# Attention kernel on eight cores: first slices loaded in other pieces, and the first projection's passes in another order

## The edit

The host lays x transposed and Wq transposed out as one row per partition and cuts it in five pieces. In columns of 4 bytes, a slice being 512 of x and then 512 of Wq, piece 0 is x and Wq's left half of slice 0; piece 1 is Wq's right half of slice 0 and the left half of x of slice 1; piece 2 is the rest of slice 1; pieces 3 and 4 are slices 2 and 3. In all slices ScalarE now rounds the left half of x and the right half of Wq, and VectorE the right half of x and, in two parts, the left half of Wq. VectorE makes the low part of Wq in two halves. TensorE's passes are reordered in all slices, in the last one too. One matmul pair on noise ahead of the first product is left out (10 becomes 9).

```diff
-WARM_FLAT, WARM_UP = 2, 10
-SHARED_SLICES = 2
+WARM_FLAT, WARM_UP = 2, 9
+FRONT = (768, 512, 768, 1024, 1024)
+FRONT_AT = [sum(FRONT[:k]) for k in range(len(FRONT))]
...
-            xw_s = sb("xw_s", [C, ROWS + D], F32, early)
-            xt_s, wq_s = xw_s[:, :, 0:ROWS], xw_s[:, :, ROWS:]
+            xw_s = sb("xw_s", [C * (ROWS + D)], F32, early)
+            slices = xw_s[:].rearrange("p (c n) -> p c n", c=C)
+            xt_s, wq_s = slices[:, :, 0:ROWS], slices[:, :, ROWS:]
...
-            for c in range(C):
-                sp.dma_start(xw_s[:, c], xw[c]).then_inc(xw_in[c], 16)
+            for k, (at, n) in enumerate(zip(FRONT_AT, FRONT)):
+                src = xw[P * at:P * (at + n)].rearrange("(p n) -> p n", p=P)
+                sp.dma_start(xw_s[:, at:at + n], src).then_inc(front_in[k], 16)
...
+            def high_high(c, o):
+                return pe.matmul(bank[:, 4 + o], wq_h[:, c, cols(o)], xt_h[:, c], start=c == 0, stop=False,
+                                 skip_group_check=True)
+            def high_low(c, o):
+                return pe.matmul(bank[:, 4 + o], wq_l[:, c, cols(o)], xt_h[:, c], start=False, stop=c == C - 1,
+                                 skip_group_check=True)
+            def low_high(c, o):
+                return pe.matmul(bank[:, 4 + o], wq_h[:, c, cols(o)], xt_l[:, c], start=False, stop=False,
+                                 skip_group_check=True)
             for c in range(C):
+                pe.wait_ge(xt_left, c + 1)
+                pe.wait_ge(xt_right, c + 1)
+                pe.wait_ge(wq_first, c + 1)
+                high_high(c, 0)
+                pe.wait_ge(wq_second, c + 1)
+                high_high(c, 1)
+                if c == 0:
+                    pe.wait_ge(wq_lo_left, c + 1)
+                    for o in (0, 1):
+                        high_low(c, o)
+                pe.wait_ge(wq_right, c + 1)
+                for o in (2, 3):
+                    high_high(c, o)
+                pe.wait_ge(xt_lo, c + 1)
                 if c < C - 1:
...
+                    for o in range(C):
+                        low_high(c, o)
+                    if c > 0:
+                        pe.wait_ge(wq_lo_left, c + 1)
+                        for o in (0, 1):
+                            high_low(c, o)
+                    pe.wait_ge(wq_lo_right, c + 1)
+                    for o in (2, 3):
+                        high_low(c, o)
                 else:
-                    pe.wait_ge(xt_lo, c + 1)
-                    pe.wait_ge(wq_lo, c + 1)
                     for o in range(C):
-                        times(bank[:, 4 + o], (wq_h[:, c, cols(o)], wq_l[:, c, cols(o)]), (xt_h[:, c], xt_l[:, c]),
-                              False, True).then_inc(q_done, 1)
+                        low_high(c, o)
+                        if o == 0:
+                            pe.wait_ge(wq_lo_left, c + 1)
+                        elif o == 2:
+                            pe.wait_ge(wq_lo_right, c + 1)
+                        high_low(c, o).then_inc(q_done, 1)
...
+            round_x_left(0, 0)
+            round_wq_right(0, 1)
+            round_x_left(1, 1)
+            round_wq_right(1, 2)
+            for c in (2, 3):
+                round_x_left(c, c + 1)
+                round_wq_right(c, c + 1)
...
+            for c, k in enumerate((0, 2, 3, 4)):
+                dve.wait_ge(front_in[k], 16)
+                dve.tensor_copy(xt_h[:, c, HALVES[1]], xt_s[:, c, HALVES[1]]).then_inc(xt_right, 1)
+                dve.tensor_copy(wq_h[:, c, 0:P], wq_s[:, c, 0:P]).then_inc(wq_first, 1)
+                dve.tensor_copy(wq_h[:, c, P:2 * P], wq_s[:, c, P:2 * P]).then_inc(wq_second, 1)
+                if c == 0:
+                    lower_wq_left(c)
+                    lower_x(c)
+                else:
+                    lower_x(c)
+                    lower_wq_left(c)
+                dve.wait_ge(wq_right, c + 1)
+                right = HALVES[1]
+                minus_hi(wq_l[:, c, right], wq_s[:, c, right], wq_h[:, c, right]).then_inc(wq_lo_right, 1)
```

More of the change, by code:

```diff
@@ L143, in gnn_attention @@
         t_s = sb("t_s", [KT, ROWS])
-        xw_in = [sem(f"xw_in{c}") for c in range(C)]
+        front_in = [sem(f"front_in{k}") for k in range(len(FRONT))]
         wk_in = [sem(f"wk_in{c}") for c in range(C)]
@@ L151, in gnn_attention @@
         out_stored = sem("out_stored")
-        xt_hi, xt_right, xt_lo = sem("xt_hi"), sem("xt_right"), sem("xt_lo")
-        wq_first, wq_hi, wq_lo = sem("wq_first"), sem("wq_hi"), sem("wq_lo")
+        xt_left, xt_right, xt_lo = sem("xt_left"), sem("xt_right"), sem("xt_lo")
+        wq_first, wq_second, wq_right = sem("wq_first"), sem("wq_second"), sem("wq_right")
+        wq_lo_left, wq_lo_right = sem("wq_lo_left"), sem("wq_lo_right")
         wk_hi, wk_lo = sem("wk_hi"), sem("wk_lo")
@@ L274, in _ @@
                 if c < C - 1:
[L275 to L278, removed]
                     for o in range(C):
[L280 to L283, removed]
@@ L284, in _ @@
-                    pe.wait_ge(xt_lo, c + 1)
-                    for o in range(C):
-                        pe.matmul(bank[:, 4 + o], wq_h[:, c, cols(o)], xt_l[:, c], start=False, stop=False,
-                                  skip_group_check=True)
-                    pe.wait_ge(wq_lo, c + 1)
[L289 to L295, removed]
-                        times(bank[:, 4 + o], (wq_h[:, c, cols(o)], wq_l[:, c, cols(o)]), (xt_h[:, c], xt_l[:, c]),
-                              False, True).then_inc(q_done, 1)
+                        low_high(c, o)
@@ L405, in seed, with round_x_left, round_wq_right @@
                                ACT.Copy).then_inc(seeded, 1)
[L407 to L410, removed]
+            def round_x_left(c, k):
+                act.wait_ge(front_in[k], 16)
+                act.activation(xt_h[:, c, HALVES[0]], xt_s[:, c, HALVES[0]], ACT.Copy).then_inc(xt_left, 1)
+            def round_wq_right(c, k):
+                act.wait_ge(front_in[k], 16)
+                act.activation(wq_h[:, c, HALVES[1]], wq_s[:, c, HALVES[1]], ACT.Copy).then_inc(wq_right, 1)
+            round_x_left(0, 0)
[5 more added lines that the diff above has]
+                round_wq_right(c, c + 1)
             def round_wk(o):
@@ L542, in split_pieces, with lower_x, lower_wq_left @@
                 minus_hi(lo_part[:, two], raw[k][:, two], hi_part[:, two]).then_inc(piece_lo, 1)
[L544 to L553, removed]
-                else:
[L555 to L559, removed]
+            def lower_x(c):
+                dve.wait_ge(xt_left, c + 1)
+                dve.wait_ge(xt_right, c + 1)
+                minus_hi(xt_l[:, c], xt_s[:, c], xt_h[:, c]).then_inc(xt_lo, 1)
+            def lower_wq_left(c):
+                dve.wait_ge(wq_first, c + 1)
+                dve.wait_ge(wq_second, c + 1)
+                left = HALVES[0]
+                minus_hi(wq_l[:, c, left], wq_s[:, c, left], wq_h[:, c, left]).then_inc(wq_lo_left, 1)
+            for c, k in enumerate((0, 2, 3, 4)):
[6 more added lines that the diff above has]
+                    lower_x(c)
+                else:
+                    lower_x(c)
[3 more added lines that the diff above has]
+                minus_hi(wq_l[:, c, right], wq_s[:, c, right], wq_h[:, c, right]).then_inc(wq_lo_right, 1)
             dve.wait_ge(bias_in, 16)
@@ L807, with front @@
     WqT = np.asarray(L0_gnn_Wq).T.reshape(C, P, D)
+    def front(core):
+        return np.concatenate([xT[core], WqT], axis=2).transpose(1, 0, 2).reshape(P, -1)
     shared = {
@@ L820 @@
         own = {
-            "xw": np.ascontiguousarray(np.concatenate([xT[core], WqT], axis=2)), "x": np.ascontiguousarray(x[rows]),
+            "xw": np.concatenate([front(core)[:, at:at + n].ravel() for at, n in zip(FRONT_AT, FRONT)]), "x": np.ascontiguousarray(x[rows]),
             "adj": np.ascontiguousarray(adj[rows].reshape(ROWS, NB, PIECES, P).transpose(1, 3, 2, 0)),
```

## The computation

```python
q = x @ Wq.T + bq
k = key @ Wk.T + bk
v = value @ Wv.T + bv
scores = (q @ k.T) / sqrt(4096) * adj
scores = where(abs(scores) < 1e-5, -1e9, scores)
h = softmax(scores) @ v
out = layernorm(x + h @ Wm.T + bm)
# x, key, value: 4096 x 512; adj: 4096 x 4096; weights: 512 x 512; all float32
```

## The kernel as it stood

| what | value |
|---|---|
| time, median of 3 runs | 231.28 us (231.19 to 231.41) |
| time of the profiled execution | 230.75 us |
| its span, slowest core | 229.0 us (cores 227.6 to 229.0) |
| TensorE matmul busy | 223.7 us (98%) |
| TensorE weight load busy | 186.3 us (81%) |
| VectorE busy | 193.5 us (84%) |
| ScalarE busy | 118.1 us (52%) |
| chain that ended last | TensorE 96%, VectorE 1%, issue 1% |
| granted TensorE clock, all cores | 0.996 to 1.0 |

### Its profile

The page is one execution under the profiler, slowest core; times in us unless marked ns, Lnnn a source line. Parts: engine busy times, 40 slices in busy tenths (PEclk is TensorE's granted clock), DMA queues, the critical chain, the costliest instruction groups (busy, mean ns, idle before and its releaser), DMA issues.

```text
span 229.0 us, 2558 instructions; the slowest of 8 cores (227.6 to 229.0 us)
## 1 busy us (share of the span) xinstructions
PE 223.7 (98%) x996; PEld 186.3 (81%) x996; DVE 193.5 (84%) x213; ACT 118.1 (52%) x134; POOL 20.4 (9%) x16
## 2 busy tenths in 40 slices
PE   8999999999999999999999999999999999999992
PEld 8888888888888888888888888888888888888881
DVE  1789989797099999998899999999999999843763
ACT  2259697553157755753324865655555566310422
POOL 0002300000000000000003006600000000005022
PEclk9999999999999999999999999999999999999999
DMA  6899974004999785582502842505050000000013
GB/s 137 266 345 341 332 256 172 3 0 155 275 306 323 262 332 180 186 274 101 178 0 72 263 139 79 173 10 158 29 183 0 0 3 0 0 0 0 3 46 137
DMA packets 10141, 32.74 MB, mean 143 GB/s; under 512 B 785, under 2 KB 913, under 8 KB 8082
## 3 DMA queue, kind: packets, MB, share of 16 engines
q1 hardware_dynamic: 10130, 32.58, 43.8%
HBM read 31.53 MB, written 1.05 MB: 142 GB/s over the span
## 4 chain that ended last, share of the span: by engine, by line
PE 96%; DVE 1%; issue 1%; POOL 0%; POOLq 0%; ACT 0%; ACTq 0%
PE bank L259 30%; PE bank L257 30%; PE bank L258 30%; PE bank L270 2%; PE bank L282 1%; PE bank L286 1%; PE bank L290 1%; PE bank L267 1%; PE bank L354 0%; PE bank L347 0%; PE bank L350 0%; DVE y L758 0%; DVE stats L766 0%; POOLq L89 0%; POOL rs L522 0%
## 5 line engine op out<-in xcount | busy, mean ns | idle before, releaser
L257 PE MATMUL bank<-qp_h,hi 128*128 128x512 f32 x128 | 49.8, 389 | 0.0
L258 PE MATMUL bank<-qp_l,hi 128*128 128x512 f32 x128 | 49.8, 389 | 0.0
L259 PE MATMUL bank<-qp_h,lo 128*128 128x512 f32 x128 | 49.8, 389 | 0.0
L257 PE MATMUL bank<-p_h,hi 128*128 128x512 f32 x124 | 48.2, 389 | 0.0
L258 PE MATMUL bank<-p_l,hi 128*128 128x512 f32 x124 | 48.2, 389 | 0.0
L259 PE MATMUL bank<-p_h,lo 128*128 128x512 f32 x124 | 48.2, 389 | 0.0
L535 DVE TENSOR_TENSOR lo<-raw,hi 128x1024 fp32r<-128x1024 f32 x34 | 42.0, 1243 | 0.1
L391 ACT ACTIVATE hi<-raw 128x1024 fp32r<-128x1024 f32 x34 | 35.4, 1046 | 6.7 <-DMA raw<-keyT_in 6.7
L447 ACT ACTIVATE mag<-t_s 128x1024 f32<-128x1024 f32 (+1 forms) x17 | 17.2, 1011 | 32.9 <-DVE t_s L613 32.9
L463 ACT ACTIVATE p_h<-t_s 128x1024 fp32r<-128x1024 f32 (+1 forms) x17 | 17.2, 1010 | 32.7 <-PE bank L259 32.6
L613 DVE TENSOR_TENSOR t_s<-bank,adj_s 128x1024 f32<-128x1024 f32 (+1 forms) x17 | 19.7, 1160 | 10.7 <-DMA adj_s<-adj_in 7.0
(11 more groups left out here) (103 smaller groups left out, 251.3 us busy)
## 6 DMA issues: line engine op xcount, KB each, us to landing
raw<-keyT_in SPq DMA_DIRECT2D x8, 1024.0 KB, 11.1
adj_s<-adj_in SPq DMA_DIRECT2D x8, 1024.0 KB, 8.6
raw<-value_in SPq DMA_DIRECT2D x8, 1024.0 KB, 6.0
xw_s<-xw_in SPq DMA_DIRECT2D x4, 512.0 KB, 7.8
wk_s<-Wk_in SPq DMA_DIRECT2D x4, 256.0 KB, 9.7
raw<-WmT_in SPq DMA_DIRECT2D x1, 1024.0 KB, 17.5
raw<-Wv_in SPq DMA_DIRECT2D x1, 1024.0 KB, 7.7
y<-x_in SPq DMA_DIRECT2D x1, 1024.0 KB, 6.6
```

The lines of the kernel that those rows point to most:

```text
L257: pe.matmul(dst, ah, bh, start=start, stop=False, skip_group_check=True)
L258: pe.matmul(dst, ah, bl, start=False, stop=False, skip_group_check=True)
L259: return pe.matmul(dst, al, bh, start=False, stop=stop, skip_group_check=True)
```

## Measured

The edit hardly moved the run time (+0.5%).

| what | before | after |
|---|---|---|
| ratio of the times, 95% interval | 1 | 1.005 (1.0033 to 1.0068) |
| undisturbed times, all runs of the comparison | 230.60 to 231.41 us | 231.82 to 232.11 us |
| profiled execution: time, span of the slowest core | 230.75, 229.0 us | 231.99, 230.2 us |
| mean of the spans of the 8 cores, profiled executions | 228.36 us | 229.80 us |

The changed kernel is slower by half a per cent, 1.16 us of 231.28; 231.25 us was forecast, with a range that ended at 231.6. In many executions some cores ran at a granted clock of 0.81 to 0.88 and took about 250 us or more; the times and "the mean span" (the mean over all cores of all runs that were at 0.98 or more, with its standard error) leave them out, while first casts, gaps and last stores are counted on all eight cores of a trace.

What follows compares the result with a forecast made beforehand. TensorE, busy 98% of the span, was taken to bound the kernel. With 0.7 us won at the start and 0.68 us given back at the handover, the end hardly moves: 231.25 us, range 230.8 to 231.6.

Steps and rivals of the forecast that it cites:

- 0.7 won: Start: a first piece 128 KB smaller lets TensorE begin the second slice 0.58 to 0.79 us earlier, say 0.7.
- nothing later changes: After the handover to the products with Wk: later loads carry the same bytes, so no further time is gained or lost.
- the same 1 MB has landed: Start, second slice: complete only with the same bytes as before, casts at 7.92, so products not before 8.50 us.
- The slower case that the prediction named: Start: starting a load costs more than its bytes, the 0.68 us loss remains, 231.9 us; slower by over 0.2% had 0.14.
- 0.68 given back: Last slice's handover to Wk: first output group finished three products later, so the next stage starts 0.68 us later in the slice.

## Review

### Why the prediction was wrong: nothing was won, and the end was not where it was thought

The prediction set 0.7 us won at the start against 0.68 us given back where the first stage hands over to the next, and said that nothing later changes, so 231.25 us. Measured was a ratio of 1.005, 1.16 us more. Two of its steps failed ("0.7 won" and "nothing later changes"), and one held. In the means over the cores of one trace each, the changed kernel's 1.44 us are 0.18 by the last slice's first product, 0.51 at the handover, 0.08 on the long way after it, and 0.67 after TensorE's last product. Beside the forecast instead of beside the kernel before, the missing lead is the larger miss: 0.88 us (0.18 lost for 0.7 won), against 0.67 at the end, which stood in the sum at nothing.

**The main cause of the slower time is at the end: "nothing later changes" failed.** The change gives ScalarE four operations more, with their waits. With that, a packet of instructions that comes about 1 us after the end of the kernel before comes within 0.1 to 0.6 us of the last store's issue. ScalarE's last operation then starts 0.33 instead of 0.05 us after its wait is over, on every core, and on five or six of eight cores the last store is 0.2 to 1 us longer under way (mean 2.84 and 2.98 us in two traces, against 2.45). It is shown from both sides. Four tiny ScalarE copies added to the kernel before bring the gap and the packet on eight cores of eight, late stores on three, and 0.25 us in the mean of the cores' spans (errors 0.13 and 0.08). Sixteen more added to the changed kernel, which move the packet to 198 us, take gap and late stores away and 0.73 us (errors 0.09 and 0.05) with them, more than half of the 1.34 us that the changed kernel was behind the kernel before in the same comparison. The Trainium skill says, in "Runtime: NRT & Kernel Launch", section "Instruction fetch mechanics", that the instruction memory is refilled in blocks of 256 instructions and that crossing a boundary is "mostly hidden". By that page a handful of instructions can decide where a fetch falls; the traces agree with that, and show a crossing that is not hidden, 0.28 us at the gap alone. The packet starts only after the delayed operation has begun, so what ScalarE does in those 0.28 us the traces don't show.

**"0.7 won" failed.** The first piece did land early: the first casts moved forward by 0.86 us in the mean (0.58 forecast). The first product moved by only 0.53, as on five of the eight cores TensorE was still in its products on noise when the casts were done (on one, casts from 3.69 and noise until 5.45). That isn't what decided, though: the step that "the same 1 MB has landed" by the same time is false. VectorE's first cast of the second slice came at 8.08 us instead of 7.32. With the pieces alone in the kernel before it came at 8.04; over all traces it lies between 7.16 and 7.34 with four loads and between 7.82 and 8.08 with five. The DMA engines were busy all this time (mean share 1.0 from 2.5 us to that cast, before and after): by the windows view (GB/s times length, summed, mean over the cores) about 1.38 MB had been moved when the second slice could be used before, and about 1.56 MB after, for the same 1 MB of it. Bytes of later loads pass while the last ones of this piece are missing. Before, TensorE came to the second slice 1.29 us after its first cast, in the mean, so it had slack there on most cores; after, 0.65, and 0.57 or 0.58, which is the casts alone, on six of eight cores, so there the landing sets its start. The result is a start of the second slice of 8.73 us instead of 8.61: no lead but 0.12 us lost. The pieces alone cost 0.08 us of mean span, within error of zero. The slower case that the prediction named, a first piece that lands no earlier (231.9 us), is not what happened. The Trainium skill ("DMA: Bandwidth & Descriptors", section "Why a DMA increments its semaphore by 16 and not by 1") says that a load is spread over up to 16 engines which finish independently, and counts as landed only with the last; by that page more bytes moved need not mean an earlier landing, and the 1.56 MB agree.

**"0.68 given back" held, a little smaller.** The four high-high products of the last slice were put ahead, so the first bank of q is finished by the sixth product instead of the third, and TensorE stands idle until ScalarE and VectorE have split it. From the slice's first product to the first with Wk it took 3.24 us instead of 2.72, a loss of 0.52. The forecast that the next stage starts 3.40 us into the slice took the whole 2.27 us between the bank's last product and the next stage as a chain; 0.16 of it was TensorE's own queue. The order alone in the kernel before cost 0.50 us of mean span; the old order in the changed kernel brought the 2.72 us back (2.82 on one core).

Together: 0.73 (fetch at the end) and 0.50 (order) and 0.08 (pieces) are 1.31 us, of 1.34 measured. This closes only with the fetch's price in the changed kernel; with the 0.25 us that it cost in the kernel before, the same sum is 0.83. The gap is the same in both, and what differs is the last store: 0.13 us longer with the four copies in the kernel before (mean 2.58), 0.39 and 0.53 in two traces of the changed kernel.

What stays open is why. With the packet beside it, the last store took over 2.6 us on 16 cores of 32: 3 of 8 with four copies added to the kernel before, 2 with the changed kernel's last slice in the old order, 5 and 6 in the changed kernel itself. In the four traces without it, it did so on none of 32. The late stores go with a slow packet: the packet itself took 0.67 to 1.72 us on those 16 cores, and 0.33 to 0.69 on the other 16, and the late stores end in packets of 2 KB that come one at a time. That would fit a DMA engine which serves both and falls behind, but the traces don't name a packet's engine, and what makes it slow on one core and not on the next they don't show.

### What to carry to other kernels

An early piece is worth what the next wait lets through: before splitting a load, look at how long after each landing the bounding engine gets there, on all cores, and allow for later landings of the pieces behind (0.7 us here). Where an accumulation ends in a handover, finish the first bank first; putting passes together that free the start costs at the other end. And when an instruction more or less changes the end of a kernel by some tenths of a microsecond, look for an instruction packet beside the last operations, in the kernel before also just behind its end, and try to move it with a few small instructions in a stretch where that engine has time (sixteen did it here).

### What the runs showed of the hardware that was not expected

- Four ScalarE copies of one column each, 225 us ahead of the end, made the end later: gap before the last operation 0.34 instead of 0.05 us, mean span +0.25 us. Sixteen more in the value stage of the changed kernel made it earlier: -0.73 us.
- With an instruction packet within 0.1 to 0.6 us of its issue, the last store of 256 KB took up to 3.45 us; without one 2.41 to 2.57 us on every core of every trace.
- Five loads of 384, 256, 384, 512 and 512 KB instead of four of 512 KB made the first 384 KB usable 0.8 us earlier (4.95 to 4.19 with the pieces alone), and the first 1 MB 0.7 us later (7.32 to 8.04).
- The landing of the first load differs between cores of one execution by up to 1.4 us (first casts at 4.21 to 5.64 us before; the prediction's 5.58 was one of the late ones, the mean is 4.95), so a reading from the slowest core alone misjudges such a stretch.
